# The last expert stage's down projection, from single-precision products to split products of rounded parts

### Which function is being tuned?

```python
h = jax.nn.relu(jnp.einsum('btd,edf->ebtf', x, W1) + b1[:, None, None, :])   # D=192 -> FF=768
y = jnp.einsum('ebtf,efd->ebtd', h, W2) + b2[:, None, None, :]              # FF=768 -> D=192
ff = jnp.einsum('ebtd,bte->btd', y, combine)
return _layernorm(x + ff, ln2_g, ln2_b)
```

### What was edited?

The second weight of each expert is loaded into one float32 buffer (memory that an earlier stage used) and split into `wc_hl`, which holds hi and lo side by side: ScalarE makes hi, VectorE makes lo. ScalarE writes `hT` into one buffer of a tile in place of two; VectorE makes `h_hi` and `h_lo` from it, two chunks of 384 at a time. For each of the 18 products of a tile TensorE takes h_hi times [hi | lo] (384 columns) and h_lo times hi (192 columns) in place of one float32 product of 192 columns. The two halves of the bank are added to `acc` separately, so VectorE has six weighted additions for each tile and not three.

```diff
@@ -2158,18 +2158,21 @@
 
     nc = k.nc
     S = {n: k.sem("x1_" + n) for n in ("twice", "padded", "x_hi", "x", "b_in", "w1_in", "wa_hi", "wa_lo", "wb_hi", "wb_lo",
-                                       "up", "act", "down", "acc")}
-    w2_in = [k.sem(f"x1_w2_in{u}") for u in range(2)]
+                                       "up", "act", "down", "acc", "w2_in", "wc_hi", "wc_lo", "h_hi", "h_lo")}
     UP_BANKS, DOWN_BANK = 4, 4
+    HP = MC // 2
     with ExitStack() as ctx, nc.Block() as block:
         wa, wb = k.sb(ctx, "x1_wa", [P, FF]), k.sb(ctx, "x1_wb", [P, FF])
-        wc = k.sb(ctx, "x1_wc", [P, 2, MC * D])
+        assert 4 * FPITCH == MC * D
+        wc = k.hz[:, :, :, :].rearrange("p a b l -> p (a b l)").rearrange("p (m d) -> p m d", m=MC)
+        wc_hl = k.sb(ctx, "x1_wc_hl", [P, 2, MC, 2, D], F32R)
         b1 = k.sb(ctx, "x1_b1", [P, nx * MC])
         wa_hi, wa_lo = k.sb(ctx, "x1_wa_hi", [P, 2, FF], F32R), k.sb(ctx, "x1_wa_lo", [P, 2, FF], F32R)
         wb_hl = k.sb(ctx, "x1_wb_hl", [P, 2, FF], F32R)
         xa_hi, xa_lo = k.sb(ctx, "x1_xa_hi", [P, PAIRS * PC], F32R), k.sb(ctx, "x1_xa_lo", [P, PAIRS * PC], F32R)
         xb_hi, xb_lo = k.sb(ctx, "x1_xb_hi", [P, PAIRS * PC], F32R), k.sb(ctx, "x1_xb_lo", [P, PAIRS * PC], F32R)
-        hT = k.sb(ctx, "x1_hT", [P, 2, MC, PC])
+        hT = k.sb(ctx, "x1_hT", [P, MC, PC])
+        h_hi, h_lo = k.sb(ctx, "x1_h_hi", [P, 2, MC, PC], F32R), k.sb(ctx, "x1_h_lo", [P, 2, MC, PC], F32R)
 
         def run(eng, split, up, down):
 
@@ -2209,8 +2212,8 @@
                 for r in (0, D1):
                     sp.dma_start(wb[r:r + D1, :], d["w1_1"][e, P:D, :]).then_inc(S["w1_in"], 16)
 
-                wait(sp, S["down"], (e - 1) * 3 * PAIRS)
-                sp.dma_start(wc[:, e % 2, :], d["w2_1"][e]).then_inc(w2_in[e % 2], 16)
+                wait(sp, S["wc_lo"], e)
+                sp.dma_start(wc[:, :, :].rearrange("p m d -> p (m d)"), d["w2_1"][e]).then_inc(S["w2_in"], 16)
 
         @block.tensor
         def _(pe):
@@ -2235,15 +2238,19 @@
                     nc.tensor.matmul(ps, wb_hl[:, u, c], xb_lo[:, x], start=False, stop=True).then_inc(S["up"], 1)
 
             def down(t, e, j, v):
-                pe.wait_ge(w2_in[e % 2], e // 2 * 16 + 16)
+                pe.wait_ge(S["wc_lo"], e + 1)
                 for i in range(3):
-
-                    wait(pe, S["acc"], t * 3 + (i - 2))
+                    ps = k.bank[DOWN_BANK + i]
+
+                    wait(pe, S["acc"], t * 6 + (i - 2))
                     for m in range(MC):
-                        if i == 0:
-                            pe.wait_ge(S["act"], t * MC + (m + 1))
-                        mm = nc.tensor.matmul(k.bank[DOWN_BANK + i][:, 0:D], hT[:, v, m, i * P:i * P + P],
-                                              wc[:, e % 2, m * D:m * D + D], start=(m == 0), stop=(m == MC - 1))
+                        if i == 0 and m % 2 == 0:
+                            pe.wait_ge(S["h_lo"], t * HP + (m // 2 + 1))
+                        hh, hl = (a[:, v, m, i * P:i * P + P] for a in (h_hi, h_lo))
+                        nc.tensor.matmul(ps[:, 0:2 * D], hh, wc_hl[:, e % 2, m, :, :].rearrange("p a d -> p (a d)"),
+                                         start=(m == 0), stop=False)
+                        mm = nc.tensor.matmul(ps[:, 0:D], hl, wc_hl[:, e % 2, m, 0, :], start=False,
+                                              stop=(m == MC - 1))
                     mm.then_inc(S["down"], 1)
 
             run(pe, lambda e: None, up, down)
@@ -2257,13 +2264,17 @@
 
                 wait(act, S["up"], (e - 1) * PAIRS * MC)
                 nc.scalar.activation(wa_hi[:, e % 2, :], wa[:, :], ACT.Identity).then_inc(S["wa_hi"], 1)
+                act.wait_ge(S["w2_in"], e * 16 + 16)
+
+                wait(act, S["down"], (e - 1) * 3 * PAIRS)
+                nc.scalar.activation(wc_hl[:, e % 2, :, 0, :], wc[:, :, :], ACT.Identity).then_inc(S["wc_hi"], 1)
 
             def up(t, e, j, v):
                 for m in range(MC):
                     act.wait_ge(S["up"], t * MC + (m + 1))
 
-                    wait(act, S["down"], t * 3 - 3)
-                    nc.scalar.activation(hT[:, v, m, :], k.bank[(v * MC + m) % UP_BANKS][:, 0:PC], ACT.Relu,
+                    wait(act, S["h_lo"], (t - 1) * HP + (m // 2 + 1))
+                    nc.scalar.activation(hT[:, m, :], k.bank[(v * MC + m) % UP_BANKS][:, 0:PC], ACT.Relu,
                                          bias=b1[:, e * MC + m:e * MC + m + 1]).then_inc(S["act"], 1)
 
             run(act, split, up, lambda t, e, j, v: None)
@@ -2296,19 +2307,37 @@
                 dve.wait_ge(S["wb_hi"], e + 1)
                 nc.vector.tensor_tensor(wb_hl[D1:P, u, :], wb[D1:P, :], wb_hl[D1:P, u, :].bitcast(F32),
                                         ALU.subtract).then_inc(S["wb_lo"], 1)
+                dve.wait_ge(S["wc_hi"], e + 1)
+                nc.vector.tensor_tensor(wc_hl[:, u, :, 1, :], wc[:, :, :], wc_hl[:, u, :, 0, :].bitcast(F32),
+                                        ALU.subtract).then_inc(S["wc_lo"], 1)
+
+            def up(t, e, j, v):
+                for p in range(HP):
+                    m = slice(2 * p, 2 * p + 2)
+                    dve.wait_ge(S["act"], t * MC + (2 * p + 2))
+
+                    wait(dve, S["down"], t * 3 - 3)
+                    nc.vector.tensor_copy(h_hi[:, v, m, :], hT[:, m, :]).then_inc(S["h_hi"], 1)
+                    dve.wait_ge(S["h_hi"], t * HP + (p + 1))
+                    nc.vector.tensor_tensor(h_lo[:, v, m, :], hT[:, m, :], h_hi[:, v, m, :].bitcast(F32),
+                                            ALU.subtract).then_inc(S["h_lo"], 1)
 
             def down(t, e, j, v):
-                for i in range(3):
-                    at = t * 3 + i
-                    dve.wait_ge(S["down"], at + 1)
-                    if e:
-
-                        wait(dve, S["acc"], at + (1 - 3 * PAIRS))
-                    nc.vector.scalar_tensor_tensor(acc[:, j, i, :], k.bank[DOWN_BANK + i][:, 0:D],
-                                                   weights[:, bass.ds(j * (3 * nx) + (e + i * nx), 1)],
-                                                   acc[:, j, i, :], ALU.mult, ALU.add).then_inc(S["acc"], 1)
-
-            run(dve, split, lambda t, e, j, v: None, down)
+                for half in range(2):
+                    for i in range(3):
+                        at = t * 6 + (3 * half + i)
+                        if half == 0:
+                            dve.wait_ge(S["down"], t * 3 + (i + 1))
+                        if half:
+                            dve.wait_ge(S["acc"], at - 2)
+                        elif e:
+
+                            wait(dve, S["acc"], at + (4 - 6 * PAIRS))
+                        nc.vector.scalar_tensor_tensor(acc[:, j, i, :], k.bank[DOWN_BANK + i][:, half * D:half * D + D],
+                                                       weights[:, bass.ds(j * (3 * nx) + (e + i * nx), 1)],
+                                                       acc[:, j, i, :], ALU.mult, ALU.add).then_inc(S["acc"], 1)
+
+            run(dve, split, up, down)
 
 
 def experts1(k, d):
```

### What does the profiler show before the change?

One profiled execution on the slowest core, in us unless ns is written; L12 is line 12 of the kernel. 1 busy time (PEld: TensorE's weight loads), 2 busy tenths in 40 slices (PEclk: granted clock), 3 DMA queues, 4 the chain that ended last, 5 costly groups with the idle time before them and its releaser, 6 DMA issues. The chain is left out here.

```text
span 3321.6 us, 57461 instructions
## 1 busy us (share of the span) xinstructions
PE 2593.6 (78%) x16432; PEld 2185.7 (66%) x16432; DVE 1949.8 (59%) x4486; ACT 1336.9 (40%) x3125; POOL 1007.4 (30%) x682
## 2 busy tenths in 40 slices
PE   5666579716699989889998857576699997679996
PEld 3444444503589888888998854365466665469996
DVE  3344421388689998899999967864445454431113
ACT  2322200100478777777877743411223332023333
POOL 2332200000377787877877840000000000000001
PEclk9655656655799999999999977788667777589998
DMA  6443240010689988888998850482000000010000
GB/s 181 111 114 104 78 138 0 1 50 1 186 211 242 222 212 218 209 224 215 232 230 220 212 118 10 75 161 44 13 1 0 0 0 3 0 53 17 8 0 31
DMA packets 265418, 344.01 MB, mean 104 GB/s; under 512 B 94938, under 2 KB 197861, under 8 KB 265159
## 3 DMA queue, kind: packets, MB, share of 16 engines
q1 hardware_dynamic: 207974, 254.60, 28.0%
q0 software_dynamic: 57344, 88.12, 13.6%
HBM read 280.83 MB, written 60.99 MB: 103 GB/s over the span
## 5 line engine op out<-in xcount | busy, mean ns | idle before, releaser
L1163 POOL DMA_INDIRECT sum_scratch<-ro_y,ro_target x256 | 483.6, 1889 | 166.0 <-DMA sum_scratch<-ro_y,ro_target 82.8
L1269 PE MATMUL bank<-ro_wc_hl,ro_h_hi 128*128 128x384 f32 x1536 | 468.9, 373 | 0.2 <-DVE ro_wc_hl L1396 0.2
L1174 POOL DMA_INDIRECT ro_xq<-table_scratch,ro_source x256 | 368.0, 1437 | 217.9 <-DMA ro_source<-slots_scratch 132.3
L1271 PE MATMUL bank<-ro_wc_hl,ro_h_lo 128*128 128x192 f32 x1536 | 389.9, 254 | 0.0
L1297 ACT ACTIVATE ro_hT<-bank,ro_b 128x256 f32<-128x256 f32 x768 | 349.9, 482 | 13.5 <-PE bank L1248 6.3
L1271 PEld LDWEIGHTS bank<-ro_wc_hl,ro_h_lo 128*128 128x128 f32 x1536 | 299.9, 195 | 0.0
L1269 PEld LDWEIGHTS bank<-ro_wc_hl,ro_h_hi 128*128 128x128 f32 x1536 | 295.2, 192 | 0.4 <-DVE ro_wc_hl L1396 0.4
L1384 DVE TENSOR_TENSOR ro_h_lo<-ro_hT,ro_h_hi 128x512 fp32r<-128x512 f32 x384 | 266.1, 693 | 13.1
L1244 PE MATMUL bank<-ro_ga_hi,ro_wa_hi 128*128 128x256 f32 x768 | 225.7, 294 | 35.5 <-ACT ro_hT L1297 30.3
L2307 DVE SCALAR_TENSOR_TENSOR xn<-bank,combine,xn 128x192 f32 (+1 forms) x96 | 40.1, 418 | 301.7 <-PE bank L2245 301.7
L1245 PE MATMUL bank<-ro_ga_lo,ro_wa_hi 128*128 128x256 f32 x768 | 216.0, 281 | 0.0
(11 more groups left out here) (411 smaller groups left out, 6110.2 us busy)
## 6 DMA issues: line engine op xcount, KB each, us to landing
ro_wc<-in_w SPq DMA_DIRECT2D x128, 576.0 KB
ro_wa<-in_w SPq DMA_DIRECT2D x128, 384.0 KB
ro_wb<-in_w SPq DMA_DIRECT2D x256, 192.0 KB
image_scratch<-tk_hT SPq DMA_DIRECT2D x64, 192.0 KB, 3.3
filters_scratch<-hz SPq DMA_DIRECT2D x2, 3456.0 KB, 20.0
hy_T<-filters_scratch SPq DMA_DIRECT2D x24, 288.0 KB
hy_T<-filters_scratch SPq DMA_DIRECT2D x24, 252.0 KB
hy_T<-filters_scratch SPq DMA_DIRECT2D x24, 216.0 KB
```

Source lines behind the costliest of these rows:

```text
L1163: nc.gpsimd.indirect_dma_start(out=d["sum"], out_offset=bass.IndirectOffsetOnAxis(ap=target[:, w, i:i + 1], axis=0), in_=y[:, w, i, :], in ...
L1174: nc.gpsimd.indirect_dma_start(out=xq[:, w, i, :], out_offset=None, in_=d["table"], in_offset=bass.IndirectOffsetOnAxis(ap=source[:, w, i: ...
L1269: nc.tensor.matmul(ps[:, 0:2 * D], hh, wc_hl[:, w, m, :, :].rearrange("p a d -> p (a d)"), start=(m == 0), stop=False)
L1271: mm = nc.tensor.matmul(ps[:, 0:D], hl, wc_hl[:, w, m, 0, :], start=False, stop=(m == MC - 1))
```

### How long did it take before?

| what | value |
|---|---|
| time, median of 3 runs | 3319.93 us (3287.11 to 3329.89) |
| the profiled execution, its own time | 3323.55 us |
| span of its profile | 3321.6 us |
| the changed stage's matmuls, first to last start | 2935.8 to 3291.6 us |
| TensorE busy, 3110 to 3200 us | 90.00 of 90.00 us, granted clock 1.00 |
| VectorE busy, same stretch | 12.32 us |
| ScalarE busy, same stretch | 29.49 us |

### What was expected?

The prediction took TensorE to set the time of the changed stage. It summed 19 us saved over 32 tiles less 3 us exposed to -16 us, 0.5%, and forecast 3303 us, between 3275 and 3325 us.

### Faster or slower?

Faster: a run takes 0.71% less time than it did.

| what | before | after |
|---|---|---|
| time, median of 20 runs each | 3318.39 us | 3294.49 us |
| ratio, after to before | | 0.9929, 95% interval 0.9903 to 0.9954 |
| span of the profiled execution | 3321.6 us | 3293.6 us |
| stage: first up matmul to end of the last weighted addition | 2935.80 to 3292.35, 356.55 us | 2926.21 to 3264.31, 338.10 us |
| start of the stage | 2935.80 us | 2926.21 us |

The kernel is 0.7% faster, which the interval puts between 15 and 32 us. The stage that was changed is 18.45 us shorter in the trace.

What follows compares the result with a forecast made beforehand.

Steps and rivals of the forecast that it cites:

- TensorE sets the time of the stage: In the changed stage TensorE is busy throughout at full granted clock, VectorE mostly idle; a tile takes 11.08 us.
- A pair of matmuls costs 0.290 us, as in the earlier stage: In the down projection, eighteen pairs of 384 and 192 columns come to 5.22 us, saving 0.50 us a tile.
- The first up matmul behind float32 ones is dearer, 0.1 us a tile: The up projection's first matmul takes 0.47 us against the usual 0.33; the change saves perhaps 0.1 us a tile.
- 32 tiles: In the changed stage, the savings of down and up projections count over 32 tiles, 19 us in all.
- ScalarE may be held for 2 us at the second expert's weights: Weights split only after the later of two loads may hold ScalarE, then TensorE, about 2 us once.
- About 1 us of additions at the end: The last tile of the stage ends with about 1 us of further additions.
- The way to the other side: Each tile waits for VectorE's six additions, 2.5 us: 13 us a tile, kernel about 3380 us; slower by over 2%: 0.03.

Runs made afterwards that it cites:

- the widths apart: The changed kernel with a block's six 384-column matmuls first, then its six 192-column ones; stage 337.8 us, its one launch 3313.63 us.

### Why was the prediction right?

The forecast was 3303 us, 16 us less than before, in a range from 3275 to 3325 us. The launch took 3294.49 us, against 3318.39 us before in the same set of runs, a ratio of 0.9929 (0.9903 to 0.9954). The range was wide because the runs spread, and it held the time before as well, so the launch alone bears out no step; the trace of the stage has to.

The main cause is the shorter stream of TensorE in the last expert stage. A down projection takes 5.14 us in place of 5.72, an up projection behind it 5.25 in place of 5.36, and 30 such periods went from 332.40 to 311.80 us, 20.6 us less. With nothing but the float32 products put back (on the rounded parts alone), and all roundings, subtractions, buffers, loads and additions kept, a tile took 11.08 us again and the stage 358.6 us, against 338.1 us with the change and 356.6 us before.

- **TensorE sets the time of the stage: right.** With VectorE's work raised from 6.8 to 9.5 us a tile by three more subtractions, a tile in the middle stayed at 10.4 us, and TensorE waited once more than in the changed kernel, for 1.53 us; with it cut to less than half, 30 tile periods took 311.80 us, as in the changed kernel.
- **A pair of matmuls costs 0.290 us, as in the earlier stage: right, a little high.** It costs 0.286 us. In the earlier stage too the steady pairs took 0.285 us; the mean of 0.290 held a first pair of 0.35 us. The price was read from a stage that already ran the pair, and not counted by columns. Counted by columns at the pace of the wide matmul (0.177 us for 384), the pair of 576 columns would cost 0.265 us, an estimate, and a down projection would have saved 0.94 us; it saved 0.58. The matmul of 192 columns is the reason. With wide and narrow matmuls of a block run apart, the wide ones came every 0.177 us and the narrow ones every 0.108 us; with the narrow ones cut to 96 columns they still came every 0.100 us, the matmuls behind them took longer, and a tile took 10.40 us as with 192 columns (10.39). Half the columns are thus far from half the price. What in TensorE makes the floor was not measured. The Trainium skill, page "TensorE: Matmul & The Clock Gate", section "Back-to-back issue gap", has the spacing of matmuls that each bring weights set by load and matmul together, and its section "LDWEIGHTS (loading the stationary operand)" puts a load at columns divided by 1.2 in ns. That makes an estimate of 107 ns for 128 columns. The traces' spacings, 0.108 us and 0.100 us, lie near it, the second 7% below; the load's own record lasts 0.19 us in these traces, overlapping the next, so they don't show the load to be the floor. The section on the issue gap has 131 ns for matmuls of 512 columns in such a stream; here those of 384 columns stand 173 to 177 ns apart, which doesn't fit it, and the measurement decides.
- **The first up matmul behind float32 ones is dearer, 0.1 us a tile: right.** The up projection fell by 0.11 us, and rose again to 5.37 us with the float32 products back.
- **32 tiles: off by two.** The first two up projections and the last two down projections have no partner, so 30 full periods count. At 0.69 us each they made 20.6 us where the prediction had 19 for all 32. The last two down projections saved 1.2 us more.
- **ScalarE may be held for 2 us at the second expert's weights: didn't come.** Its rounding of the second expert's second weight, at 2935.74 us, followed its own work with no idle time. ScalarE was held elsewhere, for 3.9 us each at the third and the fourth expert, until TensorE had done with the buffer of the expert two before. That was not foreseen, and TensorE had no gap at any of the three.
- **About 1 us of additions at the end: right, and a like gap was missed.** The additions behind the last matmul grew from 0.42 to 1.39 us. The 0.88 us in which TensorE waits ahead of the last down projection, because the additions of the one before are still running, were not foreseen. Both went away with half the additions left out: the last two down projections took 10.92 in place of 12.98 us.
- **The way to the other side (VectorE in line with TensorE, 13 us a tile, 3380 us) didn't come**, as the two runs with more and less work for VectorE show.

What the trace of the stage gives is 18.45 us, 0.56% of the launch: 20.6 us from the periods and 1.2 us from the last two down projections, less 1.85 us at the end (0.88 of waiting and 0.97 of additions) and 1.49 us at the start, where the clock rose later (last section). The sum of the prediction, 19 less 3, came near it with a tile saving that was a little low and a delay at the second weight that didn't come, while the late clock was not in it. The measured ratio stands for 15 to 32 us. The rest of the measured 24 us isn't shown to belong to the change. The stage started between 2915.1 and 2954.9 us in the eight traces of this study, though nothing ahead of it differs but some idle ScalarE time used in one of them, so a few us of a median are no more than that.

### What carries over to other kernels?

Price a split product by a place in the same trace that already runs it, as starts from one to the next, and not by its columns: a matmul of 192 columns cost 0.108 us where one of 384 cost 0.177, so the pair cost 0.286 us and not the 0.265 us that its columns suggest, and a version with a second matmul of 384 columns was slower than float32. Where TensorE streams without a gap and VectorE is idle, work for VectorE can be nearly free up to the length of a tile (here 9.5 of 10.4 us cost one more wait, of 1.5 us, in the whole stage), except at the two ends of the stage, where the order up, then down, no longer hides it. When a launch varies by more than the gain, read the gain from the trace of the stage.

### What did the runs show of the hardware that wasn't expected?

**The clock at the start of the stage.** TensorE is idle for 23.3 us before the stage, and its first matmuls run at a granted clock of 0.50 (1.2 GHz), a matmul of 384 columns every 0.32 us. The rise to 1.00 (2.4 GHz) came after 3.0 us of matmuls in the kernel before and after 6.2 us in the kernel after. Windows view of before, then of after:

```profile
2937.00:2938.00 1.00, 1.00 (x5) 1.00 (x4) 0.00 (x0) 0.22 (x1) 0.00 (x0) 0.50 0.76 227
2938.00:2939.00 1.00, 1.00 (x6) 1.00 (x5) 0.00 (x0) 0.36 (x1) 0.00 (x0) 0.63 1.07 344
```

```profile
2931.00:2932.00 1.00, 1.00 (x5) 1.00 (x4) 0.96 (x1) 0.59 (x1) 0.00 (x0) 0.50 0.93 203
2932.00:2933.00 1.00, 1.00 (x6) 1.00 (x6) 0.00 (x0) 0.21 (x1) 0.00 (x0) 0.81 0.74 295
```

The first two up projections take 11.83 us in the one case and 13.32 in the other. Of the six experiments five were within 0.05 us of 11.83, with the change's work for VectorE in place, and one (the widths apart) took 13.25 us. So the change's work alone does not bring the late rise; whether it makes it likelier, two traces with it can't tell. It costs 1.5 us in a trace that has it.

**The time ahead of the stage.** It varies by 29 us (2915.1 to 2944.5 us) between traces with the same work ahead of the stage, more than the gain of the change, and the run with less work for VectorE, in which ScalarE also fills a buffer with zeros while idle, started at 2954.9 us. An earlier stage, which gathers and scatters tokens by DMA, from its first down matmul to its last, took 1073.1 us in the kernel before, 1080.0 us in the kernel after and 1097.7 us in the run with less work for VectorE. What makes that spread was not looked into.
